# Six experts' rows added by DMA, two scattered by TensorE, and a search whose differences are made one round ahead

## The chip, the cores and the metric

One core of a Trainium2 chip runs the whole program. The metric is the device time of one execution in microseconds (us). The engines are TensorE (PE; its weight loads are PEld), VectorE (DVE), ScalarE (ACT), GpSimd (POOL) and SyncE (SP), which only issues DMAs here. Each works through its own instructions in order, and they wait for each other by semaphores.

## The reference, cut to what matters

The program computes four residual blocks on x (2 x 512 x 128): a cross attention with 16 heads, a mixture of eight experts, a second cross attention, and a mixture of 32 experts with a shared one. The change touches the second block and the start of the third:

```python
def _L0_ffn_ref(x, Ws, bs, W1, b1, W2, b2):       # x: layernorm(x)
    xf = x.reshape(N, D)                          # N = 1024, D = 128
    k = int(CAPACITY_FACTOR * N / E)              # 128 rows for each of E = 8 experts
    route_prob = jax.nn.softmax(xf @ Ws + bs, axis=-1).T
    route_vals, routes = jax.lax.top_k(route_prob, k)
    xin = xf[routes]
    h = jax.nn.gelu(jnp.einsum('ekd,edf->ekf', xin, W1) + b1[:, None, :])
    out = jnp.einsum('ekf,efd->ekd', h, W2) + b2[:, None, :]
    out = out * route_vals[..., None]
    final = jnp.zeros((N, D)).at[routes.reshape(-1)].add(out.reshape(-1, D))
    return final.reshape(B, S, D)
```

Every expert takes the 128 tokens with the highest probability for it, so a token can go to several experts or to none. The result is added to x, normalised, and goes on to the second attention.

## The kernel before, in words

Tokens lie in eight tiles of 128 (T = 8, TB = 4 for each batch entry). The order of the work on each engine is written out by hand.

**The search** (`for k in range(SEARCH)` from L1592). For each expert the 128th largest probability is found bit by bit: ten rounds, three bits each, five on the high half of the number (`high`) and five on the low half (`code`). A round on VectorE makes seven candidates per expert (`cand`, L1601), compares all probabilities with them (`cmp`, L1604), TensorE counts the hits over all tokens by eight matmuls against ones (L1098), and VectorE keeps the candidates with at least 128 hits (L1622) and takes the largest (L1625) as the start of the next round. While TensorE counts, VectorE does small things: `k1T` (L1608), `v1` (L1612), `c1` and `M1` (L1616, L1618) for the second attention, and from the fifth round on `low_weights`, pieces of gate minus its rounded value (L1585), for the last block. TensorE fills its waits with matmuls that nobody reads (`keep_clock`, L897).

**One-hot matrices and fetches.** From the ranks VectorE makes for each expert eight one-hot matrices S (`one_hot`, L1641; from a slot number to a row of the tile). TensorE multiplies them with the row ids and with the probabilities in three bf16 parts (`slots_rows`, L1137), VectorE makes the row numbers `idx` (L1649), GpSimd fetches the expert's 128 rows of z from DRAM (`fetch`, L608), TensorE turns them (L1155), and the expert's two layers follow (`expert_h` L1165, `gelus` L783, `expert_y` L1175). After the last row numbers two reductions make `pv`, the probability of each slot (L1658). Only then does VectorE take the first y: plus bias (L1664), times pv (L1668).

**Back to the tokens.** DE = 5. For experts 0 to 4 GpSimd adds the 128 rows of y to a table in DRAM by an indirect DMA that accumulates (`add_rows`, L620): even experts to `x_rows`, which holds x, odd ones to `s_rows`, which starts as zeros. An addition waits for the previous one to the same table. On GpSimd all eight fetches come first, then the additions. For experts 5 to 7, y is cut in three bf16 parts (L1672 to L1676) and TensorE scatters it by the turned one-hot matrices (`st_turn`, L1147; `scatter`, L1184) to PSUM banks 3 and 4. SP waits for the last addition to `s_rows`, issues its two read DMAs (to `xb`), then waits for the last to `x_rows` and issues two (to `xs`) (L458 to L462). `add_moe` (L1678) adds the scattered part to `xb` and this to `xs`.

**The second attention** follows on TensorE in the order turn_x2(0), raw_scores(0), turn_x2(1), raw_scores(1), turn_probs(0), attend_1(0) (L1264 to L1273), with keep_clock between them. The dictionary `KEEP` says how many matmuls each of these calls has.

## Time and profile before

| | us |
|---|---|
| Median of three timed runs | 234.74 (234.47 to 235.84) |
| The profiled execution, its own time | 236.17 |
| Its span in the profile | 233.7 |
| Mean granted clock of TensorE, share of full | 0.991 |
| TensorE, VectorE, GpSimd, ScalarE busy | 210.4, 177.3, 115.8, 115.4 |

The span is the time from the first to the last record; 2.5 us of the execution's time lie around it. Starts in the rows below are us from the span's start. A clock of 1.00 is 2.4 GHz, 0.50 is 1.2 GHz, and the busy time of TensorE holds the matmuls that only keep the clock. An engine's idle time costs something only where the chain that ended last goes through it.

### The profile page before, as it was taken

What the parts mean: (1) busy time and instruction counts of PE and PEld (TensorE: products, weight loads), DVE (VectorE), ACT (ScalarE), POOL (GpSimd) and SP (SyncE); (2) the same over time, 40 slices, a digit from 0 to 9 for tenths busy, and PEclk for the clock granted to TensorE, in tenths of its full rate; (3) what the DMA queues carried; (4) which work ended last, traced back from release to release, by engine and by line L of the source; (5) the groups of instructions that cost most, each with busy time, mean ns of one, the idle gap of its engine ahead of it and who ended that gap; (6) DMA issues with size and microseconds to landing.
All of it is one profiled execution on the core that took longest, in us unless ns stands there. A gap on an engine that the chain in (4) does not pass through costs nothing.

```text
span 233.7 us, 4177 instructions
## 1 busy us (share of the span) xinstructions
PE 210.4 (90%) x1425; PEld 158.5 (68%) x1425; DVE 177.3 (76%) x551; ACT 115.4 (49%) x230; POOL 115.8 (50%) x135
## 2 busy tenths in 40 slices
PE   7789999999989656889997897889999999999984
PEld 2576688888889322459996655758777777777752
DVE  2699798899862888897865865997999855766674
ACT  2079485465434950006891216569555555444450
POOL 5377759958983000274770241201067767767700
PEclk9999999999999999999999799999999999999999
DMA  4907672000003991011237000000000000001001
GB/s 115 343 25 173 254 289 95 1 4 0 0 0 65 429 359 52 0 36 45 31 29 191 3 0 0 3 1 1 0 0 3 1 0 0 0 12 36 0 0 45
DMA packets 11560, 15.43 MB, mean 66 GB/s; under 512 B 885, under 2 KB 10261, under 8 KB 10901
## 3 DMA queue, kind: packets, MB, share of 16 engines
q1 hardware_dynamic: 10417, 13.81, 18.0%
q0 software_dynamic: 976, 0.85, 2.4%
q10 hardware_dynamic: 148, 0.52, 0.6%
q8 instruction: 11, 0.18, 0.3%
q14 instruction: 8, 0.07, 0.1%
HBM read 12.74 MB, written 2.42 MB: 65 GB/s over the span
## 4 chain that ended last, share of the span: by engine, by line
PE 55%; DVE 24%; DMA 7%; POOL 5%; issue 4%; ACT 3%; DVEq 0%; POOLq 0%; ACTq 0%
PE ps L1294 6%; PE ps L1296 6%; PE ps L1295 6%; PE ps L1349 3%; DMA xs<-in_x_dram 3%; PE ps L1334 3%; PE ps L1346 3%; PE ps L1347 3%; PE ps L1050 3%; PE ps L1165 3%; PE ps L1013 2%; DVE region L1641 2%; DMA x_rows<-region,idx 2%; DVE sm L1511 2%; DVE cmp L1604 2%
## 5 line engine op out<-in xcount | busy, mean ns | idle before, releaser
L641 POOL TENSOR_TENSOR hw_lo<-hw,hw_hi 128x512 fp32r<-128x512 f32 x28 | 35.5, 1293 | 21.8 <-ACT hw_hi L865 21.8
L884 ACT ACTIVATE sg<-ps 128x512 f32<-128x512 f32 x34 | 20.1, 595 | 31.0 <-PE ps L1296 26.4
L1845 DVE TENSOR_TENSOR hw<-region,ps 128x512 f32<-128x512 f32 x32 | 21.1, 686 | 14.7 <-PE ps L1334 13.1
L897 PE MATMUL ps<-ones 128*128 128x512 bf16 x91 | 25.1, 405 | 1.0 <-POOL ones L480 1.0
L1832 DVE TENSOR_TENSOR region<-sg,ps 128x512 f32<-128x512 f32 x34 | 23.1, 681 | 3.0 <-PE ps L1296 2.7
L865 ACT ACTIVATE hw_hi<-hw 128x512 fp32r<-128x512 f32 x32 | 18.9, 623 | 1.9 <-DVE hw L1845 1.8
L1050 PE MATMUL ps<-U,region 128*128 128x128 f32 x160 | 19.2, 275 | 0.2 <-ACT region L725 0.2
L574 POOL TENSOR_TENSOR region<-region,rc 128x1024 f32<-128x1024 f32 x8 | 15.3, 1917 | 8.1 <-DVE rc L1512 8.1
L1050 PEld LDWEIGHTS ps<-U,region 128*128 128x128 f32 x160 | 18.6, 192 | 0.4 <-issue 0.4
L1346 PE MATMUL ps<-hw_hi,dn_lo 128*128 128x512 f32 x34 | 17.2, 506 | 0.0
L725 ACT ACTIVATE region<-ps 128x512 f32<-128x512 f32 x16 | 8.7, 595 | 14.8 <-PE ps L1037 14.8
L503 POOL TENSOR_SCALAR veps<-mv 128x4 f32<-128x4 f32 (+3 forms) x8 | 1.9, 232 | 27.3 <-DVE mv L1409 23.4
L1294 PE MATMUL ps<-z_hi,gate_hi 128*128 128x512 f32 x33 | 13.9, 422 | 0.5 <-DVE xs L1712 0.5
L1349 PE MATMUL ps<-hw_lo,dn_hi 128*128 128x512 f32 x34 | 13.6, 401 | 0.8 <-DVE hw_lo L1850 0.6
L1294 PE MATMUL ps<-z_hi,up_hi 128*128 128x512 f32 x33 | 13.0, 394 | 1.1 <-DVE region L1832 1.1
L897 PEld LDWEIGHTS ps<-ones 128*128 128x128 bf16 x91 | 8.2, 102 | 7.9 <-issue 1.7
L1347 PE MATMUL ps<-hw_hi,dn_hi 128*128 128x512 f32 x34 | 13.4, 395 | 0.0
L775 ACT ACTIVATE wv<-ps 128x128 f32<-128x128 f32 x8 | 2.2, 278 | 22.5 <-PE ps L1155 22.4
L1500 DVE TENSOR_REDUCE mx<-ps 128x12 f32<-128x924 f32 (+1 forms) x16 | 12.5, 780 | 1.1 <-PE ps L1017 1.1
L1511 DVE TENSOR_REDUCE sm<-region 128x16 f32<-128x1232 f32 x8 | 11.4, 1431 | 2.4 <-ACT region L716 2.0
L1504 DVE TENSOR_TENSOR region<-ps,mx 128x924 f32<-128x924 f32 (+1 forms) x16 | 12.8, 800 | 0.5
L1296 PE MATMUL ps<-z_hi,gate_lo 128*128 128x512 f32 x33 | 12.9, 391 | 0.0
(313 smaller groups left out, 551.0 us busy)
## 6 DMA issues: line engine op xcount, KB each, us to landing
w1s<-in_w_dram SPq DMA_DIRECT2D x1, 2048.0 KB, 7.7
w2s<-in_w_dram SPq DMA_DIRECT2D x1, 2048.0 KB, 12.9
dn<-in_down_dram SPq DMA_DIRECT2D x1, 1088.0 KB, 8.8
gs<-in_gate_dram SPq DMA_DIRECT2D x1, 1088.0 KB, 5.0
us<-in_up_dram SPq DMA_DIRECT2D x1, 1088.0 KB, 7.4
wk<-in_w_kv_dram SPq DMA_DIRECT2D x1, 512.0 KB, 4.6
wqT<-in_wq_t_dram SPq DMA_DIRECT2D x1, 512.0 KB, 8.0
xs<-in_x_dram ACTq DMA_DIRECT2D x1, 512.0 KB, 7.3
```

Source lines behind the costliest of these rows:

```text
L641: g.tensor_tensor(hw_lo[:, n % 3, :], hidden(n), hw_hi[:, n % 3, :].bitcast(F32), ALU.subtract)\
L865: a.activation(hw_hi[:, n % 3, :], hidden(n), ACT.Copy).then_inc(hwhi_ready, 1)
L884: a.activation(sg[:, n % 2, :], bank(gate_bank(n)), ACT.Silu).then_inc(sg_ready, 1)
L897: mm(bank(b), ones16[:], ones16[:].unsqueeze(1).broadcast_to([P, 4, P]), start=True, stop=True)
L1050: ins = mm(bank(6 + s, 0, P), pT[:, s, c, :], U[:, b, c, :], start=(c == 0), stop=(c == NC - 1))
L1294: mm(to, hi[:, w], z_hi[:, r], start=True, stop=False)
L1296: return mm(to, lo[:, w], z_hi[:, r], start=False, stop=True)
L1346: mm(bank(6), dn_lo[:, w], hw_hi[:, k, :], start=(c == 0), stop=False)
L1347: mm(bank(6), dn_hi[:, w], hw_hi[:, k, :], start=False, stop=False)
L1349: mm(bank(6), dn_hi[:, w], hw_lo[:, k, :], start=False, stop=(c == CH)).then_inc(dn_done, 1)
L1832: v.tensor_tensor(hu[:, n % NHU, :], sg[:, n % 2, :], bank(up_bank(n)), ALU.mult).then_inc(hu_ready, 1)
L1845: v.tensor_tensor(hw[:, m % NHW, :], hu[:, n % NHU, :], bank(4 + m % 2), ALU.mult).then_inc(hw_ready, 1)
```

## The change

It does five things.

1. **Search.** For rounds other than the first of each half, the comparison is turned round: `pre` = half - digits is made for all seven candidates and all tokens while the counts of the round before run, and the comparison is of `pre` with the last found value. L1601 goes. Numbers are shifted up by BASE so that no difference is negative. The found value is now a sum of kept digits. The first comparisons of both halves use candidates that GpSimd makes at the start.
2. **Low weights.** `low_weights` on VectorE goes. TensorE makes gate and up minus their rounded values in twelve parts (`low_part`: a matmul of -1 times the identity with the rounded weights, one of the identity with the whole), eight in the search in place of keep_clock, two behind the ranks, two between `slots_rows`. ScalarE copies each out (`low_copy`), among its z tiles. `k1T`, `c1`, `M1` go to ScalarE, `v1` to the fifth round.
3. **Early y.** `pv` of an expert is summed directly behind its row number. The bias times pv is made ahead (`bias_rows`), y needs one instruction (`weigh_rows`), and those of experts 0 and 1 stand among the one-hot matrices of expert 7. On GpSimd the additions of experts 0 and 1 stand among the last fetches.
4. **DE = 6.** Six experts' y are added by DMAs, three to each table; two are scattered, part by part, and the order of the scatters changes.
5. **Behind the readback.** `add_moe` becomes `add_rows_back` (xs plus xb, waits for both tables) and then `add_scattered`. TensorE's order is turn_x2(0), raw_scores(0), turn_probs(0), turn_x2(1), attend_1(0), raw_scores(1), with other KEEP counts.

```diff
-CUT = 8
-DE = 5
-KEEP = {"rows": 3, "fetch": 7, "x2": 2, "raw": 0, "turn": 3, ..., "norm3": 14, "zhi": 3}
+LOW = [(0, 3 * c, min(3 * c + 3, 17)) for c in range(6)] + [(1, 3 * c, min(3 * c + 3, 17)) for c in range(6)]
+LOW_AT = 2
+DE = 6
+KEEP = {"rows": 3, "fetch": 7, "x2": 2, "raw": 8, "turn": 1, ..., "norm3": 8, "zhi": 3}
...
@@ gpsimd
-            for e in range(E0):
+            for e in range(6):
                 fetch(e)
-            for e in range(DE):
+            add_rows(0)
+            fetch(6)
+            add_rows(1)
+            fetch(7)
+            for e in range(2, DE):
                 add_rows(e)
...
@@ scalar
+            def low_copy(n):
+                j, c0, c1_ = LOW[n]
+                act.wait_ge(low_done, n + 1)
+                a.activation((gate_lo, up_lo)[j][:, P * c0:P * c1_], bank(n % 2, 0, P * (c1_ - c0)), ACT.Copy)\
+                 .then_inc(gate_split, 1)
...
+            z_tiles(0, 2)
+            for n in range(len(LOW)):
+                low_copy(n)
+                if n == 0:
+                    act.wait_ge(l1m_done, 1)
+                    a.activation(c1[:], bank(5, 256, BJ), ACT.Copy)
+                    a.activation(M1[:], bank(5, 0, BJ), ACT.Copy).then_inc(l1m_ready, 1)
+                if 1 <= n < 4:
+                    z_tiles(2 * n, 2 * n + 2)
...
@@ tensor
+            def low_part(n):
+                j, c0, c1_ = LOW[n]
+                whole, hi = ((gs, gate_hi), (us, up_hi))[j]
+                to, r = bank(n % 2, 0, P * (c1_ - c0)), slice(P * c0, P * c1_)
+                pe.wait_ge(split_hi, j + 1)
+                if n >= 2:
+                    pe.wait_ge(gate_split, n - 1)
+                mm(to, neg_r[:], hi[:, r], start=True, stop=False)
+                mm(to, ident[:], whole[:, r], start=False, stop=True).then_inc(low_done, 1)
...
-                else:
+                elif k < LOW_AT:
                     keep_clock(KEEP["search"], 6)
+                if k >= LOW_AT:
+                    low_part(k - LOW_AT)
...
-                    pe.wait_ge(idx_ready, e - 1)
+                    pe.wait_ge(pv_sum, e - 1)
...
+            scatter(1, DE + 1)
+            keep_clock(KEEP["x2"], 6)
             turn_x2(0)
             keep_clock(KEEP["x2"], 6)
             raw_scores(0)
-            turn_x2(1)
-            keep_clock(KEEP["probs"], 6)
-            raw_scores(1)
             keep_clock(KEEP["raw"], 6)
             turn_probs(0)
+            turn_x2(1)
             keep_clock(KEEP["turn"], 6)
             attend_1(0)
+            raw_scores(1)
             keep_clock(KEEP["norm3"], 6)
...
@@ vector
-                    link(v.tensor_tensor(cnd, cur[:, 0, :].unsqueeze(1).broadcast_to([P, NM, E0]),
-                                         digits[:, k % HALF, :].unsqueeze(2).broadcast_to([P, NM, E0]), ALU.add))
...
+                    v.tensor_tensor(cmp[:], pre[:, k % 2], cur[:, 0, :].unsqueeze(1).unsqueeze(1).broadcast_to([P, NM, T, E0]),
+                                    ALU.is_ge).then_inc(cmp_ready, 1)
...
+                elif k < SEARCH - 1:
+                    link(v.tensor_tensor(pre[:, (k + 1) % 2], half[:].unsqueeze(1).broadcast_to([P, NM, T, E0]),
+                                         digits[:, (k + 1) % HALF].unsqueeze(2).broadcast_to([P, NM, T, E0]), ALU.subtract))
...
+            def bias_rows(e):
+                dve.wait_ge(pv_sum, e + 1)
+                link(v.tensor_scalar(y1[:, e, :], b2s[:, e, :], pv[:, e:e + 1], None, ALU.mult))
...
+            bias_rows(0)
+            one_hot(7, 0, 3)
+            row_numbers(6)
+            weigh_rows(0)
+            one_hot(7, 3, T)
+            bias_rows(1)
+            weigh_rows(1)
+            row_numbers(7)
...
-            def add_moe(b):
+            def add_rows_back(b):
                 r = slice(TB * b, TB * b + TB)
                 dve.wait_ge(s_back, 16 * B)
+                dve.wait_ge(x_back[b], 16)
+                link(v.tensor_tensor(xs[:, r, :], xs[:, r, :], xb[:, r, :], ALU.add))
+
+            def add_scattered(b):
+                r = slice(TB * b, TB * b + TB)
                 dve.wait_ge(sc_done, b + 1)
-                link(v.tensor_tensor(xb[:, r, :], xb[:, r, :], bank(3 + b).rearrange("p (t d) -> p t d", t=TB), ALU.add))
-                dve.wait_ge(x_back[b], 16)
-                v.tensor_tensor(xs[:, r, :], xs[:, r, :], xb[:, r, :], ALU.add).then_inc(x2_ready, 1)
+                v.tensor_tensor(xs[:, r, :], xs[:, r, :], bank(3 + b).rearrange("p (t d) -> p t d", t=TB), ALU.add)\
+                 .then_inc(x2_ready, 1)
...
-            add_moe(0)
+            add_rows_back(0)
+            add_scattered(0)
             stats_of(0, TB, x2_ready, 1)
-            add_moe(1)
+            add_rows_back(1)
             scores_of(0)
+            add_scattered(1)
             stats_of(TB, T, x2_ready, 2)
```

## Rows read from the trace of the kernel before

**Rows 1.** The page's shares of the chain that ended last, by engine.
```profile
PE 55%; DVE 24%; DMA 7%; POOL 5%; issue 4%; ACT 3%; DVEq 0%; POOLq 0%; ACTq 0%
```

**Rows 2.** VectorE in the search, grouped by shape: busy us, mean ns, idle before.
```profile
L1604 DVE TENSOR_TENSOR cmp<-high,cand 128x448 bf16<-128x448 uint16 x5 | 2.0, 391 | 0.2
```

**Rows 3.** The chain that ended last, one round and the end: start us, us, what.
```profile
79.55 0.23 DVE cand L1601
...
79.80 0.40 DVE cmp L1604
...
80.24 0.40 PE ps L1098 x8
...
81.21 0.23 DVE cand L1601
...
95.03 0.20 DVE ge L1627
```

**Rows 4.** GpSimd's timeline from the last fetch on: start us, us, operation, idle before.
```profile
111.04 0.94 POOL L608 DMA_INDIRECT wqT<-z_rows,idx  x1 [1.19 <-DVE idx L1649]
112.28 1.63 POOL L620 DMA_INDIRECT x_rows<-region,idx  x1 [0.31 <-issue]
...
116.45 1.55 POOL L620 DMA_INDIRECT x_rows<-region,idx  x1 [0.65 <-issue]
...
120.74 1.64 POOL L620 DMA_INDIRECT x_rows<-region,idx  x1 [0.65 <-issue]
```

**Rows 5.** The chain that ended last, from the last addition to the second attention.
```profile
120.74 4.48 DMA x_rows<-region,idx
...
125.23 2.75 DMA xs<-x_rows
...
128.08 0.70 DVE xs L1684
...
128.91 0.64 PE ps L1224 x4
...
134.82 0.44 PE ps L1237 x4
```

**Rows 6.** TensorE's timeline: float32 and rounded matmuls, clock-keeping, the last scatters.
```profile
16.94 1.01 PE L1013 MATMUL ps<-M,zT 128*128 128x462 f32 x2 [0.50 <-ACT zT L675]
...
29.93 0.37 PE L1016 MATMUL ps<-M_lo,zq_hi 128*128 128x462 f32 x1
...
83.80 0.81 PE L897 MATMUL ps<-ones 128*128 128x512 bf16 x3
...
123.38 3.52 PE L1184 MATMUL ps<-yp,region 128*128 128x128 bf16 x60
```

**Rows 7.** VectorE's timeline: row number of expert 5 and eight one-hot matrices.
```profile
106.97 0.22 DVE L1649 TENSOR_SCALAR idx<-ps 128x1 int32<-128x1 f32 x1
107.11 1.39 DVE L1641 TENSOR_SCALAR region<-slot_no,slot 128x128 bf16<-128x128 bf16 x8
```

**Rows 8.** SP's queue: both halves of the first readback.
```profile
121.84 0.91 SPq L462 DMA_DIRECT2D xb<-s_rows  x2
```

**Rows 9.** DMA issues between 80 and 130 us: median us to landing.
```profile
wqT<-z_rows,idx POOLq DMA_INDIRECT x8, 2.5
x_rows<-region,idx POOLq DMA_INDIRECT x3, 3.6
s_rows<-region,idx POOLq DMA_INDIRECT x2, 3.4
```

**Rows 10.** Windows of 1 us: engines' busy us, granted clock, DMA share, GB/s.
```profile
127.00:128.00 1.00, 0.00 (x0) 0.00 (x0) 0.03 (x1) 0.00 (x0) 0.00 (x0) 1.00 1.07 322
...
130.00:131.00 1.00, 0.77 (x5) 0.78 (x6) 0.97 (x4) 0.17 (x1) 0.74 (x2) 0.80 0.00 0
...
133.00:134.00 1.00, 1.00 (x5) 0.56 (x3) 0.97 (x4) 0.48 (x2) 0.00 (x0) 0.50 0.00 0
```

**Rows 11.** ScalarE's timeline: the exponentials of the second attention, first half.
```profile
133.90 0.46 ACT L805 ACTIVATE p<-p 128x308 f32<-128x308 f32 x1 [0.52 <-DVE p L1700]
```

More of the change, by code:

```diff
@@ L33 @@
 SEARCH, HALF = 10, 5
-FIRST_LO, ABOVE = 1, 40000
+BASE, FIRST_LO, ABOVE = 7 << 12, 1, 40000
 NM = 7
@@ L46 @@
 CATCH_UP = 14
-CUT = 8
-DE = 5
-KEEP = {"rows": 3, "fetch": 7, "x2": 2, "raw": 0, "turn": 3, "start": 8, "context": 2, "softmax": 8, "search": 3, "ranks": 9, "probs": 2, "norm3": 14, "zhi": 3}
+LOW = [(0, 3 * c, min(3 * c + 3, 17)) for c in range(6)] + [(1, 3 * c, min(3 * c + 3, 17)) for c in range(6)]
+LOW_AT = 2
+DE = 6
+KEEP = {"rows": 3, "fetch": 7, "x2": 2, "raw": 8, "turn": 1, "start": 8, "context": 2, "softmax": 8, "search": 3, "ranks": 9, "probs": 2, "norm3": 8, "zhi": 3}
 NHU, NHW = LEAD + 3, 3
@@ L763, in _ @@
             load_table(ACT.Gelu_apprx_tanh)
+            act.wait_ge(l1k_done, 1)
+            a.activation(k1T[:], bank(3, 0, BJ), ACT.Identity, bias=cl[:, 5:6]).then_inc(l1k_ready, 1)
             for whole, hi, name in ((gs, gate_hi, "gate"), (us, up_hi, "up")):
@@ L766, in _, with z_tiles @@
                 a.activation(hi[:], whole[:], ACT.Copy).then_inc(split_hi, 1)
[L767 to L770 removed]
+            def low_copy(n):
[3 more added lines that the diff above has]
+                 .then_inc(gate_split, 1)
+            def z_tiles(t0, t1):
+                for t in range(t0, t1):
+                    a.activation(z[:, t, :], xs[:, t, :], ACT.Identity, bias=nmr[:, t:t + 1], scale=rstd[:, t:t + 1])\
+                     .then_inc(zn_ready, 1)
+            act.wait_ge(nmr_ready, 1)
+            z_tiles(0, 2)
[7 more added lines that the diff above has]
+                    z_tiles(2 * n, 2 * n + 2)
             def rows_turned(e):
@@ L1141, in st_turn @@
             def st_turn(e):
-                pe.wait_ge(pv_sum, 2)
+                pe.wait_ge(pv_sum, E0)
                 if e > DE:
@@ L1179, in scatter @@
             def scatter(b, e):
-                pe.wait_ge(yp_ready, e - DE + 1)
-                for t in range(TB):
-                    for part in range(3):
+                for part in range(3):
+                    pe.wait_ge(yp_ready, 3 * (e - DE) + part + 1)
+                    for t in range(TB):
                         ins = mm(bank(3 + b, P * t, P), ST[:, e - DE, TB * b + t, :], yp[:, e - DE, part, :],
@@ L1189, in _ @@
             slots_rows(0)
-            keep_clock(KEEP["rows"], 6)
+            low_part(10)
             slots_rows(1)
-            keep_clock(KEEP["rows"], 6)
+            low_part(11)
             slots_rows(2)
@@ L1214, in _ @@
                     scatter(0, DE)
-            scatter(0, DE + 1)
+            for e in range(DE + 1, E0):
+                scatter(0, e)
             scatter(1, DE)
-            scatter(1, DE + 1)
-            scatter(0, DE + 2)
-            scatter(1, DE + 2)
             def turn_x2(b):
@@ L1678, in add_moe @@
-            def add_moe(b):
+            bias_rows(0)
[6 more added lines that the diff above has]
+            row_numbers(7)
+            bias_rows(2)
+            bias_rows(3)
+            for e in range(2, E0):
+                weigh_rows(e)
+                if e + 2 < E0:
+                    bias_rows(e + 2)
+            def add_rows_back(b):
                 r = slice(TB * b, TB * b + TB)
```

153 lines of the change are left out of this document (69 added, 84 removed).

## The prediction

> **What bounds the kernel now.** I read first the shares of the chain that ended last: TensorE carries 55% of the span, VectorE 24%, DMAs 7%, GpSimd 5% [rows 1]. Most of TensorE's part lies in the last expert stage, which the change leaves alone, so I followed the chain through the stage of the first experts. It has three pieces. From 77.9 to 95.0 us it is the ten rounds of the threshold search, where VectorE and TensorE take turns and nothing overlaps [rows 2, 3]. From 97 to about 117 it changes between one-hot matrices (VectorE) and expert matmuls (TensorE). From 117 to 128 it is neither: GpSimd adds y rows to two tables in DRAM, each addition waiting for the one before it on the same table, and at the end both tables are read back [rows 4, 5]. TensorE finishes its scatter at 126.9 and then stands still until 128.91 [rows 5, 6]. So the end of this stage is set by the DMA chain, and what is won ahead of it counts only as far as it starts that chain earlier.
>
> **The search.** A round takes 81.21 - 79.55 = 1.66 us: candidates 0.23, comparison 0.40, counts on TensorE 0.40, then threshold and reduction, and about 0.02 to 0.05 between each [rows 3]. The change removes the candidates from nine rounds: 9 x (0.23 + 0.02) = 2.3 us. The op before the reduction has two tensor sources now, as the candidates have, and one afterwards; I bound this by nothing and by 0.03 less, ten times: 0 to 0.3. I take 2.4 us (2.3 to 2.6). In their place comes a subtraction of 448 16-bit elements behind the comparison. Its nearest row is the comparison itself, 0.391 [rows 2]; it starts some 0.31 after the comparison's start and is done at 0.72, the counts come back at 0.87. It is hidden by 0.15; were it at one element per 1 ns, it would stick out by 0.1 a round. The copies for k1T, v1, c1 and M1 go to other places at no cost; they were under the counts too.
>
> On TensorE a low part replaces three clock-keeping matmuls (0.81 with the pipeline's fill) [rows 6]. It is one rounded matmul of 384 columns (under the 0.37 with fill that one of 462 takes) and one float32 matmul of 384: 462 take 1.01 with fill, so 0.8 at most [rows 6]. Together 0.8 to 1.1 from 0.22 after the counts' start; the next counts come 1.4 after it. Cover remains, 0.1 to 0.4. ScalarE evacuates each part in about 0.5 and has 1.4 per round; its z tiles come out 3 to 4 us later than before, and the store of z still lands far ahead of the first gather. The VectorE subtractions of low weights that go (sixteen; six in the search) were in waits already: nothing gained on the path.
>
> **One-hot matrices and fetches.** All starts 2.4 earlier. Each expert's sum of pv now follows its row number: 0.14 by the spacing of two issues (106.97 to 107.11) [rows 7]. Only where VectorE is the slower side do they show: two or three of them, 0.3. So the first six experts run 2.2 ahead of before. TensorE then saves one turning of S (0.45), and the last y is some 3.2 ahead, since no scatter stands before it. The waits on pv_sum in slots_rows stand ahead of in-order TensorE work, but the sum is made 0.14 behind the row number, before S is complete: nothing.
>
> **The additions.** The first one started at 112.28, after all fetches [rows 4]. Now y of expert 0 is weighed between the one-hots of expert 7. Expert 6's one-hots ended at 107.11 + 5 x 0.17 = 108.0 [rows 7], so 105.8 afterwards; then bias 0.3, three one-hots 0.5, row number and sum 0.27, weighing 0.3: 107.1, and 0.27 later GpSimd starts: 107.4. It then works without a break: addition 1.63, gap 0.3, fetch 0.94, gap 0.3 [rows 4]. Fetch 6 at 109.3, addition 1 at 110.5, fetch 7 at 112.4, addition 2 at 113.7. Additions to one table start 4.2 apart (112.28, 116.45, 120.74) [rows 4], so addition 4 starts at 117.9, addition 3 between them at 115.6, and addition 5, the new one, 1.63 + 0.3 after addition 4: 119.9. Fetches 6 and 7 are delayed behind two additions; they land 2.5 us after their start [rows 9], at 111.8 and 114.9, and expert rows 7 are wanted near 116.1. Cover 1.1.
>
> So the last addition starts 0.8 before that of the kernel before (119.9 against 120.74), though everything ahead of it is 2.2 to 5 earlier. Addition 4 landed after 4.48, while the readback of the other table ran beside it [rows 5, 8]; the median is 3.6 for x_rows, which holds this slow one, and 3.4 for s_rows [rows 9]. Addition 5 has nothing beside it: 3.5, landing at 123.4 (3.4 to 4.5 as bounds).
>
> **The readback.** SP reads s_rows first, then x_rows, in order. Before, the s table was finished early, was read under the last addition, and only x was left: issued at 125.23, first half there 2.75 later [rows 5]. Now the last addition goes to the s table, so x_rows, complete at 121.5, stands queued behind that wait. All four reads go out after 123.4. The two s issues take 0.91 on SP [rows 8], then the first x half cannot be there before 2.75: 127.1 at the least. One MB at 322 GB/s [rows 10] is 3.2 us from about 124.6, the first x half is three quarters of it: 127.0, and with ramp and receipt up to 128.3. I take 127.7: 0.3 less than the 128.0 of before.
>
> **After the readback.** Before, xb plus the scattered part was made while waiting, and one addition of 0.70 followed [rows 5]. Now add_rows_back (0.70) and add_scattered (0.70) both come behind the readback, though the scatter ended at about 122: +0.7. TensorE's last scatter ends at 123.4, keep-clock at 123.8, and turn_x2(0) starts at 129.3: 5.5 us of standing still instead of 2.0. The clock had dropped once already: with 2.0 us idle behind the scatters (ended 126.9) [rows 5, 6] the granted clock was 0.80 in 130 to 131 and still at the lower level, 1.2 GHz, in 133 to 134 [rows 10]. I expect 1.2 GHz from the first transposes on: they took 0.64 at full clock, so +0.3, and the two keep-clock matmuls behind them now outlast ScalarE's copy: +0.1. raw_scores(0) ran at 1.2 GHz before too.
>
> The Trainium skill (TensorE: Matmul & The Clock Gate, section on HAM oscillation) says that a kernel whose TensorE waits for DMAs between groups of matmuls is set back to half clock in each wait and pays the warm-up every time. The trace agrees as to the drop [rows 10]; by that rule the change, with a longer wait, would make this stretch slower, and that rival stands below with its own price.
>
> Against it: raw_scores(1) and turn_x2(1) leave the path. turn_probs(0) started at 134.82 although ScalarE's exponentials ended at 134.36 [rows 5, 11]: 0.46 gained, if the eight new keep-clock matmuls are done by then. Later loops are unchanged.
>
> **Sum**, at attend_1(0): readback -0.3, second addition +0.7, cold transposes +0.4, new order -0.45: +0.35. On the profiled execution (236.17, span 233.7) that gives 236.5; the three timed runs have their median at 234.74, 1.4 lower, and I put the difference on that: 235.1 us. Its own range is 234.0 to 236.3. A measurement here can tell about 1% (2.35 us) from no change.
>
> **Rivals.**
> *The gain comes through* (0.20). The DMA chain follows on landing alone (3.5 instead of 4.2 per pair, -0.7 on addition 4), reads overlap well (127.1 instead of 127.7, -0.6), and the clock holds (-0.4, and raw_scores(0) at full speed another -0.5), with the order's -0.45 as taken. Then 235.1 - 2.2 to 2.7, about 232.4 to 232.9, and a bit less if the expert stage's 2.6 is carried whole: 232.3. For it: the experts really end 2.2 to 2.6 earlier. Against it: 4.2 is seen twice.
> *The clock stays low* (0.15), the slower side. It decides if TensorE is still at 1.2 GHz when raw_scores(0) ends, near 132.7, and for 3 us more. Then the eight keep-clock matmuls take 8 x 0.43 = 3.4 instead of 1.7 (three take 0.81 with fill at full clock [rows 6]) and hold turn_probs(0) to 136.1 or beyond, +0.7; its transposes and attend_1(0) cost 0.4 and 0.9 more: 235.1 + 2.0 = 237.1 to 237.4. For it: 5.5 us idle, and the clock needed until 134 last time after a start at 128.9. Against it: work is dense from 129.3 on.
> *The last landing is slow anyway* (0.11): 4.48 is a matter of the last addition and not of the reads beside it. +1.0: 236.1.
> *The change does not do what it says* (0.04): a low part holds the counts or the subtraction isn't hidden; the 2.4 are eaten, the additions start 2.4 later: 237.5.
>
> **How the numbers follow.** Forecast 0.50, others as given. Over 1% faster lies only in the first rival: 0.20. Over 1% slower: the clock and the void change, 0.15 + 0.04 = 0.19. Within 1%: 0.50 + 0.11 = 0.61. The range goes from 232.6, where part of the first rival is left out, to 237.2.
>
> **What would show it.** Ten rounds in 14.6 to 14.8 us with the subtraction inside the counts; the first addition near 107.4, the sixth near 119.9; four reads issued after 123.4 and none before; two VectorE additions of 0.70 behind the first x half; TensorE idle over 5 us ahead of turn_x2(0) and a granted clock of 0.5 from there; turn_probs(0) directly behind the exponentials. It is wrong if x_rows is back before 127, if the additions start closer than 4.2, or if the counts wait for a low part.

## The result, and the profile after

The changed kernel takes 237.69 us (median of 4 runs, 237.35 to 238.50), the kernel before 234.87 (4 runs): ratio 1.0129, interval 1.0099 to 1.016. It is slower, above the forecast (235.1) and above the range (232.6 to 237.2). Its profiled execution took 237.35 us, with a span of 235.6 against 233.7.

The shares of the chain that ended last (the pieces of work that the end of the program waited for) hardly move: TensorE 2 points more than in [rows 1], VectorE one less.

```profile
PE 57%; DVE 23%; DMA 7%; POOL 5%; issue 4%; ACT 3%; SPq 0%; DVEq 0%; POOLq 0%; ACTq 0%
```

The chain in the search, one round and the stall of another (start us, us, what), against [rows 3]:

```profile
79.12 0.40 DVE cmp L1640
...
79.57 0.39 PE ps L1137 x8
79.97 0.03 issue
80.00 0.02 DVEq L1651
80.02 0.05 issue
80.06 0.23 DVE best L1652
...
80.61 0.40 DVE cmp L1640
...
82.98 0.02 DVEq L1651
83.00 0.41 issue
```

The subtraction for the next round, on VectorE's timeline, is over at 79.82, before the counts:

```profile
79.43 0.39 DVE L1649 TENSOR_TENSOR pre<-high,digits 128x448 uint16<-128x448 uint16 x1
```

The candidates are gone. A round takes 80.61 - 79.12 = 1.49 instead of 1.66. But between the end of the counts (79.97) and `best` (80.06) there are now three pieces, 0.10 us, with a row DVEq (VectorE's queue taking a semaphore wait). The fourth round stands still for 0.41 there. From the second round on the counts start 0.05 behind the end of each comparison, where before they started 0.04 to 0.05 behind it, so the low parts do not hold them.

GpSimd's timeline (start us, us, operation, idle before), against [rows 4]:

```profile
108.20 1.63 POOL L620 DMA_INDIRECT x_rows<-region,idx  x1 [1.22 <-DVE region L1693]
110.14 1.00 POOL L608 DMA_INDIRECT wqT<-z_rows,idx  x1 [0.30 <-issue]
111.44 1.59 POOL L620 DMA_INDIRECT s_rows<-region,idx  x1 [0.30 <-issue]
113.33 0.99 POOL L608 DMA_INDIRECT wqT<-z_rows,idx  x1 [0.30 <-issue]
114.63 1.57 POOL L620 DMA_INDIRECT x_rows<-region,idx  x1 [0.30 <-issue]
116.51 1.56 POOL L620 DMA_INDIRECT s_rows<-region,idx  x1 [0.30 <-DVE region L1693]
118.67 1.55 POOL L620 DMA_INDIRECT x_rows<-region,idx  x1 [0.61 <-DVE region L1693]
120.67 1.55 POOL L620 DMA_INDIRECT s_rows<-region,idx  x1 [0.44 <-issue]
```

The first addition comes 4.1 us earlier than in [rows 4], the last only 0.07 earlier. The profile puts the wait of the fifth addition (118.67) down to the y that VectorE finished at 118.29. That one is expert 5's; the y of expert 4, which this addition takes, was done at 116.40, and its other condition is the landing of the third addition (114.63).

The chain from the last addition on, against [rows 5]:

```profile
120.67 3.29 DMA s_rows<-region,idx
...
124.97 3.61 DMA xs<-x_rows
...
128.70 0.70 DVE xs L1732
...
129.43 0.70 DVE xs L1737
...
130.17 1.11 PE ps L1266 x4
...
132.14 1.82 PE ps L1272 x8
133.96 2.78 PE ps L924 x8
136.74 0.46 PE ps L1279 x4
```

SP's queue, the four reads:

```profile
124.02 0.91 SPq L462 DMA_DIRECT2D xb<-s_rows  x2
124.97 1.05 SPq L462 DMA_DIRECT2D xs<-x_rows  x2
```

Windows of 1 us (engines' busy us, granted clock, DMA share, GB/s), against [rows 10]:

```profile
126.00:127.00 1.00, 0.00 (x0) 0.00 (x0) 0.00 (x0) 0.00 (x0) 0.00 (x0) 1.00 1.07 309
127.00:128.00 1.00, 0.00 (x0) 0.00 (x0) 0.00 (x0) 0.00 (x0) 0.00 (x0) 1.00 1.12 315
...
129.00:130.00 1.00, 0.00 (x0) 0.00 (x0) 0.97 (x2) 0.00 (x0) 0.00 (x0) 0.57 0.00 0
130.00:131.00 1.00, 0.83 (x4) 0.83 (x5) 0.96 (x5) 0.00 (x0) 0.00 (x0) 0.50 0.00 0
...
133.00:134.00 1.00, 1.00 (x6) 0.90 (x6) 0.00 (x0) 0.00 (x0) 0.25 (x1) 0.50 0.00 0
...
136.00:137.00 1.00, 1.00 (x8) 0.59 (x7) 0.96 (x3) 0.46 (x1) 0.00 (x0) 1.00 0.00 0
```

TensorE's timeline, its first work behind the readback (in brackets the idle time before it):

```profile
130.17 1.11 PE L1266 MATMUL ps<-ident,xs 128*128 128x128 f32 x4 [5.12 <-DVE xs L1737]
```

Four reads now lie in a row behind the last landing; both VectorE additions follow; TensorE has stood still for 5.12 us, runs at 1.2 GHz (0.50) in 130 to 131 and in 133 to 134, and at 2.4 GHz again in 136 to 137; and the eight keep-clock matmuls (L924 x8) take 2.78 and end last on the chain, 0.26 behind the exponentials, as ScalarE's timeline has them:

```profile
136.02 0.46 ACT L832 ACTIVATE p<-p 128x308 f32<-128x308 f32 x1 [4.10 <-DVE p L1754]
```

**A measure without upstream noise.** The search's first comparison starts at 78.13 before and 77.55 after, and between 77.5 and 79.1 over all profiled executions of this study. All kernels with the new search are alike up to there, and they spread as widely. So I compare four stretches behind it: to the first addition, from there to the last addition, to turn_x2(0), to attend_1(0). Behind attend_1(0) the distance between the changed kernel and the one before stays at 1.9 us. Starts in us, and the sum of the stretches against before:

| kernel | comparison | first add. | last add. | turn_x2(0) | attend_1(0) | stretches | sum, against before |
|---|---|---|---|---|---|---|---|
| before | 78.13 | 112.28 | 120.74 | 128.91 | 135.94 | 34.15, 8.46, 8.17, 7.03 | 57.81 |
| after | 77.55 | 108.20 | 120.67 | 130.17 | 137.88 | 30.65, 12.47, 9.50, 7.71 | 60.33, +2.52 |
| e1 | 77.90 | 108.55 | 120.94 | 131.88 | 138.92 | 30.65, 12.39, 10.94, 7.04 | 61.02, +3.21 |
| e2 | 78.12 | 108.77 | 121.15 | 129.97 | 137.68 | 30.65, 12.38, 8.82, 7.71 | 59.56, +1.75 |
| e3 | 77.51 | 108.17 | 120.50 | 129.83 | 137.66 | 30.66, 12.33, 9.33, 7.83 | 60.15, +2.34 |
| e4 | 78.10 | 108.75 | 119.28 | 128.11 | 135.15 | 30.65, 10.53, 8.83, 7.04 | 57.05, -0.76 |
| e5 | 77.60 | 107.32 | 120.64 | 130.56 | 138.27 | 29.72, 13.32, 9.92, 7.71 | 60.67, +2.86 |
| e6 | 78.32 | 111.85 | 119.93 | 129.37 | 137.54 | 33.53, 8.08, 9.44, 8.17 | 59.22, +1.41 |
| e7 | 78.20 | 107.92 | 118.49 | 126.31 | 133.13 | 29.72, 10.57, 7.82, 6.82 | 54.93, -2.88 |
| e8 | 78.21 | 112.39 | 120.51 | 128.81 | 135.09 | 34.18, 8.12, 8.30, 6.28 | 56.88, -0.93 |
| e9 | 77.75 | 107.47 | 119.83 | 128.69 | 137.29 | 29.72, 12.36, 8.86, 8.60 | 59.54, +1.73 |
| e10 | 79.07 | 108.77 | 119.54 | 127.10 | 133.80 | 29.70, 10.77, 7.56, 6.70 | 54.73, -3.08 |
| e11 | 77.83 | 108.46 | 120.76 | 131.14 | 138.18 | 30.63, 12.30, 10.38, 7.04 | 60.35, +2.54 |
| e12 | 77.69 | 108.32 | 118.65 | 126.61 | 133.42 | 30.63, 10.33, 7.96, 6.81 | 55.73, -2.08 |
| e13 | 78.93 | 112.44 | 120.49 | 128.41 | 135.22 | 33.51, 8.05, 7.92, 6.81 | 56.29, -1.52 |
| e14 | 77.90 | 108.53 | 119.01 | 126.80 | 133.47 | 30.63, 10.48, 7.79, 6.67 | 55.57, -2.24 |
| e15 | 77.90 | 108.52 | 120.91 | 129.75 | 137.45 | 30.62, 12.39, 8.84, 7.70 | 59.55, +1.74 |

For the change the stretches say: 3.50 won up to the first addition, 4.01 lost between first and last, 1.33 lost in the readback, 0.68 lost behind it: +2.52, close to the 2.8 of the medians. One gain lies ahead of all stretches: the first candidates, which VectorE made in 0.26 before the first comparison, are made elsewhere. Over the table the sum and the measured ratio times 234.87 agree within 1 us, but for e8, e12 and e13, where they are 1.3 to 1.4 apart: one execution stands there for a median.

### The profile page after: what moved, and what is told of

Same layout as the page of the kernel before. It is cut to its first block, busy times and chain, and to the rows that moved or that the text cites. A ratio compares the mean times of both kernels' runs of the same rounds, so it can differ in the third digit from the quotient of the medians.

```text
span 235.6 us, 4134 instructions
## 1 busy us (share of the span) xinstructions
PE 213.8 (91%) x1391; PEld 161.7 (69%) x1391; DVE 170.8 (72%) x533; ACT 120.5 (51%) x245; POOL 118.3 (50%) x137
## 4 chain that ended last, share of the span: by engine, by line
PE 57%; DVE 23%; DMA 7%; POOL 5%; issue 4%; ACT 3%; SPq 0%; DVEq 0%; POOLq 0%; ACTq 0%
PE ps L1337 6%; PE ps L1338 6%; PE ps L1339 6%; PE ps L1392 3%; DMA xs<-in_x_dram 3%; PE ps L1209 3%; PE ps L1377 3%; PE ps L1389 3%; PE ps L1390 3%; PE ps L1077 3%; PE ps L924 2%; PE ps L1040 2%; DVE region L1672 2%; PE ps L1219 2%; DVE sm L1554 2%
## 5 line engine op out<-in xcount | busy, mean ns | idle before, releaser
L924 PE MATMUL ps<-ones 128*128 128x512 bf16 x53 | 17.1, 461 | 1.0 <-POOL ones L480 1.0
L1543 DVE TENSOR_REDUCE mx<-ps 128x12 f32<-128x924 f32 (+1 forms) x16 | 12.5, 780 | 1.0 <-PE ps L1044 1.0
L1338 PE MATMUL ps<-z_lo,gate_hi 128*128 128x512 f32 x33 | 12.9, 391 | 0.0
L1338 PE MATMUL ps<-z_lo,up_hi 128*128 128x512 f32 x33 | 12.9, 390 | 0.0
## 6 DMA issues: line engine op xcount, KB each, us to landing
w2s<-in_w_dram SPq DMA_DIRECT2D x1, 2048.0 KB, 12.5
```

What stands on the lines that cost most here:

```text
L924: mm(bank(b), ones16[:], ones16[:].unsqueeze(1).broadcast_to([P, 4, P]), start=True, stop=True)
L1338: mm(to, hi[:, w], z_lo[:, r], start=False, stop=False)
```

## The experiments

Each "e" number is a kernel; the ratio is to the kernel before on the same chip, and the brackets hold its 95% interval. The kernel before has medians of 234.83 to 235.96 on the chips of the experiments, so two experiments are compared by their ratios rather than by their medians. Keep-clock matmuls are also called fillers. If not said otherwise, the base is the changed kernel.

**e1: keep TensorE busy over the readback.** Theory: the clock costs about 1.2 us. Rival: it costs nothing that ends last.

```
             scatter(1, DE + 1)
-            keep_clock(KEEP["x2"], 6)
+            keep_clock(24, 6)
```

> Edit: 24 instead of 2 clock-keeping matmuls between the last scatter and turn_x2(0); nothing else. Theory clock (the long idle ahead of the readback drops TensorE to 1.2 GHz and this costs time until 136): granted clock 1.00 from 124 to 140, turn_x2(0) again 0.64 instead of 1.11 us, raw_scores(0) about 1.2 instead of 1.8, turn_probs(0) at the end of the exponentials; attend_1(0) starts 1.0 to 1.4 us earlier than in the changed kernel, total about 236.4. Rival (the path there is VectorE and DMA, the clock only shows on filler): total unchanged within 0.4 us, at 237.7.

Measured: 238.24 us, ratio 1.0133 (1.0046 to 1.022). The clock held. TensorE's timeline (L1266 transposes, L1272 raw scores):

```profile
131.88 0.66 PE L1266 MATMUL ps<-ident,xs 128*128 128x128 f32 x4 [1.70 <-DVE xs L1737]
...
133.23 1.11 PE L1272 MATMUL ps<-M,zT 128*128 128x77 f32 x8 [0.26 <-ACT zT L739]
134.18 1.89 PE L924 MATMUL ps<-ones 128*128 128x512 bf16 x8
```

The last stretch falls from 7.71 to 7.04: that, 0.67, is what 1.2 GHz costs here; the whole stretch is at a granted clock of 1.00. But the stretch before grew by 1.44. SP's queue shows where:

```profile
124.30 0.91 SPq L462 DMA_DIRECT2D xb<-s_rows  x2
125.26 2.56 SPq L462 DMA_DIRECT2D xs<-x_rows  x2
```

Issuing the two x reads took 2.56 us, against 1.05 in the changed kernel, and the first half came 5.03 after its issue. The gain of 1.0 to 1.4 that the theory had did not come; why the issue was slow is open.

**e11: the same with 18.** Is the slow issue bad luck of one program?

```
-            keep_clock(KEEP["x2"], 6)
+            keep_clock(18, 6)
```

> The changed kernel with 18 keep-clock matmuls, not 2, behind the last scatter: they end near 128.7, turn_x2(0) starts near 130.2. Theory (clock low from 129 on costs 0.9 between the first VectorE addition and turn_probs; with 24 the gain was eaten by a readback 1.4 later, which belongs to that program and not to the clock): clock 1.00, turn_probs(0) at 135.8, total 236.6 to 237.0. Rival (a longer TensorE stream slows the readback each time): readback leg over 4.5 again and total 237.7 or more.

Measured: 238.45, ratio 1.0124 (1.0066 to 1.0182); the x issues took 2.10, the third stretch 10.38, the fourth 7.04 again. The rival holds as to the fact: with a long filler behind the scatters the readback is slow, twice out of two. Its cause stays open.

**e2: x first.** Is the queue order on SP what costs?

```
-            for w, (table, tile, back) in ((1, (s_rows, ...)), (0, (x_rows, ...))):
+            for w, (table, tile, back) in ((0, (x_rows, ...)), (1, (s_rows, ...))):
```

> Edit: SP waits for and reads x_rows first and s_rows second. Theory queue (x_rows, complete near 122, stands behind the wait for the last addition, so that four reads follow it): x is read under the last addition, after it only two reads, the first VectorE addition starts near 127.3 instead of 128.7; total 1.2 us less, 236.5. Rival (the reads share the DMA engines with the last addition, whose landing then takes 4.5 instead of 3.3 as it did in the kernel before): landing 1.2 later, total gain under 0.3 us, 237.4 to 237.7.

Measured: 237.08, ratio 1.0114 (1.0012 to 1.0216). The x reads leave at 122.63, the s reads at 124.70; third stretch 8.82, 0.68 less. In the trace the order is worth 0.7 and no more, since xs + xb needs both tables; the ratio is too wide to tell it from the changed kernel's. The rival's slow landing did not come here: the last addition took 3.53.

**e3: the scattered sum merged into xb, under the readback, as before the change.**

```
-    dve.wait_ge(x_back[b], 16)
-    link(v.tensor_tensor(xs[:, r, :], xs[:, r, :], xb[:, r, :], ALU.add))
+    dve.wait_ge(sc_done, b + 1)
+    link(v.tensor_tensor(xb[:, r, :], xb[:, r, :], bank(3 + b)..., ALU.add))
...
-    dve.wait_ge(sc_done, b + 1)
-    v.tensor_tensor(xs[:, r, :], xs[:, r, :], bank(3 + b)..., ALU.add)
+    dve.wait_ge(x_back[b], 16)
+    v.tensor_tensor(xs[:, r, :], xs[:, r, :], xb[:, r, :], ALU.add)
```

> Edit: the scattered part is added to xb first, as soon as s_rows is back, and this sum to xs when x_rows is back (the order of the kernel before). Theory (the second VectorE addition of 0.70 us came onto the path): s_rows is back about 1 us ahead of the first half of x_rows, so the first addition is hidden, turn_x2(0) starts 0.6 to 0.7 us earlier; total 237.0. Rival (s_rows comes back with x_rows, all four reads end together): gain under 0.2.

Measured: 237.74, ratio 1.0124 (1.008 to 1.0168). One addition of 0.70 left the path, the x leg was 4.04 instead of 3.61: third stretch 9.33, 0.17 less. With six additions the merge alone buys nothing that can be measured.

**e15: both, with x first and the scattered sum added to it while s is still coming.** The swap of e2, and in the order of e3 `x_back` and `sc_done` ahead of the first addition, `s_back` ahead of the second.

> The changed kernel, six experts by DMA, with x_rows read first and the scattered sum added to it while s_rows is still on its way. Theory (queue order 0.6, one VectorE addition 0.7, the rest of the loss is the sixth addition itself and the clock): first VectorE addition near 127, second at 128.5, turn_x2(0) at 129.2, clock 0.5 from there, total 236.3 to 236.6, still slower than before. Rival (the order of the reads and the second addition are the whole loss): 235.0.

Measured: 237.63, ratio 1.0115 (1.003 to 1.02). VectorE's timeline:

```profile
125.99 0.69 DVE L1732 TENSOR_TENSOR xs<-xs,ps 128x512 f32<-128x512 f32 x1 [2.69 <-DMA xs<-x_rows]
129.00 0.69 DVE L1737 TENSOR_TENSOR xs<-xs,xb 128x512 f32<-128x512 f32 x1 [2.33 <-DMA xb<-s_rows]
```

x is ready 3 us ahead, yet the s table, behind the sixth addition, comes at 129.0. turn_x2(0) starts 0.5 later than the theory had it. Here the last addition did land late, after 4.30, with the x reads issued at 122.25, 1.3 behind its start; the changed kernel's took 3.29 with no read beside it. The median is 1 us above what the theory expected. Order and second VectorE addition are not the whole loss: the rival (235.0) falls.

**e4: five experts by DMA, three scattered; all else as changed.**

```
-DE = 6
+DE = 5
...
-            scatter(1, DE + 1)
+            for e in range(DE + 1, E0):
+                scatter(1, e)
```

> Edit: DE = 5, so five experts are added by DMA and three scattered, with early y, low parts, search and order as in the changed kernel. Theory (the sixth addition and what hangs on it is the loss): the fifth addition starts at 118.7, x_rows lands at 122.0 to 123.1, s_rows was read before it, x is back at 125 to 126 instead of 128.6; the scatter of three experts ends near 125.5 and now ends with it; turn_x2(0) near 127 to 127.5 instead of 130.2, idle of TensorE under 2 us; total about 234 to 234.7. Rival (three experts' scatters on VectorE and TensorE end last): turn_x2(0) not before 128.5, total 236 or more.

Measured: 234.88, ratio 0.9986 (0.9949 to 1.0024): 2.8 us less than the changed kernel by the medians, 3.4 by the ratios. The last addition comes 1.9 earlier in the second stretch (12.47 to 10.53), the s reads run under its landing, and with the three scatters TensorE idles for only 1.07, and the transposes take 0.66 at full clock. SP's queue and TensorE's timeline:

```profile
120.39 0.91 SPq L462 DMA_DIRECT2D xb<-s_rows  x2
...
128.11 0.66 PE L1266 MATMUL ps<-ident,xs 128*128 128x128 f32 x4 [1.07 <-DVE xs L1738]
```

One line of the change carries its whole loss. The rest of the change, by itself, is as fast as the kernel before.

**e5: one wait per round.** The step counter that a later wait goes by is raised without waiting at once:

```
-    link(v.tensor_tensor(pre[:, (k + 1) % 2], half..., digits..., ALU.subtract))
+    steps[0] += 1
+    v.tensor_tensor(pre[:, (k + 1) % 2], half..., digits..., ALU.subtract).then_inc(dve_step, 1)
```

> Edit: the subtraction in the search still signals, but VectorE no longer waits for it by itself ahead of the counts; the next linked instruction's wait covers it. Theory wait (a second wait ahead of the counts' wait costs 0.07 us in each round with a subtraction, since VectorE's queue takes it up only when it stands in front): from counts to the next op 0.02 instead of 0.10, round 1.40 to 1.42 instead of 1.49, ge 0.6 us earlier after the first comparison (15.3 instead of 15.9), total 0.6 less than the changed kernel if the rest shifts along: about 237.1. Rival (the 0.10 is TensorE's semaphore, delayed by the low part's matmuls): rounds unchanged at 1.49, total unchanged.

Measured: 237.75, ratio 1.0109 (1.0076 to 1.0142). The same pieces of the chain:

```profile
79.10 0.40 DVE cmp L1640
...
79.94 0.02 issue
79.96 0.23 DVE best L1654
...
80.52 0.40 DVE cmp L1640
```

The DVEq row is gone, the round is 1.42, the stall of 0.41 is gone too: first comparison to `ge` 15.00 instead of 15.93. The first addition comes 0.93 earlier, and nothing is left of it at the last (second stretch 13.32), as GpSimd's timeline says:

```profile
118.78 1.55 POOL L620 DMA_INDIRECT x_rows<-region,idx  x1 [1.61 <-DMA x_rows<-region,idx]
```

The fifth addition waited 1.61 for the landing of the third and started 5.04 after it (113.74). In the changed kernel 4.04 lay between them, and in e9 below, which has the single wait too, 4.08. So in this execution the spread of one landing took the 0.93. The ratios (1.0109 and 1.0129) are too near each other, for their intervals, to tell a gain of 0.9 us from none.

**e6: the old tail and the old order on GpSimd under the new search.** DE = 5, fetches first, the merge of e3, the orders and keep-clock counts of before.

```
-            for e in range(6):
-                fetch(e)
-            add_rows(0)
...
+            for e in range(E0):
+                fetch(e)
+            for e in range(DE):
+                add_rows(e)
...
+            raw_scores(0)
+            turn_x2(1)
+            raw_scores(1)
+            turn_probs(0)
```

> Edit: search, low parts, pv and bias as in the changed kernel; DE = 5, all fetches ahead of the additions, merging, order and clock-keeping of the second attention as in the kernel before. Theory (the front part gains 1.5 us at the slots and the tail alone loses 4): additions, readback and all behind come 1.2 to 1.5 earlier than in the kernel before; total 233.3 to 233.7. Rival (part of the loss lies in the low parts or the early pv): total 234.5 or more.

Measured: 237.46 (5 runs, 235.67 to 237.80), ratio 1.0078 (1.0038 to 1.0118), 4 us above the theory and inside the rival's "234.5 or more", though nothing in the trace points at the low parts. Its first comparison to first addition is 33.53, only 0.6 less than before: with all fetches ahead, GpSimd starts adding after the eighth fetch. Of the 0.97 that the search won behind its first comparison 0.35 is gone by then, about what the prediction gave the new pv sums (0.3). The x leg (from the issue of the x reads to the first half's arrival) took 4.42 though almost no data moved behind 127 (20 GB/s from 127 to 128); TensorE idled for 2.67 and the clock fell to 0.50:

```profile
129.37 1.12 PE L1262 MATMUL ps<-ident,xs 128*128 128x128 f32 x4 [2.67 <-DVE xs L1734]
```

This program's readback is as unexplained as that of e1.

**e8: eight keep-clock matmuls ahead of turn_x2(0) in the kernel before.**

```
+            keep_clock(8, 6)
             turn_x2(0)
```

> Edit in the kernel before: eight clock-keeping matmuls in its 2.0 us of idling ahead of turn_x2(0). Theory clock (the drop from 130.6 to 134 comes from that idling and costs time): granted clock 1.00 through 129 to 134, raw_scores(0) about 1.1 instead of 1.67, total 0.5 to 0.8 less: 234.1 to 234.4. Rival (the clock is not what ends last there): total within 0.2 of the kernel before.

Measured: 235.41, ratio 1.0019 (0.9995 to 1.0043). The clock is 1.00 throughout this stage and the last stretch 6.28 instead of 7.03, but the median does not move. The dip of [rows 10] costs 0.75 in a trace and nothing that the median shows. One reason is on record. Of the 67 runs of the kernel before on the four chips of the experiments, 38 have a mean granted clock of 0.997 or more, against 0.991 in its profiled execution. So more than half can hold no dip of that size, and there is little for e8 to remove. All four runs of the changed kernel have 0.983 to 0.985.

**e7, e9, e10, e12: what beats both.** e7 is e4 with e3's merge, e5's single wait, and more keep-clock matmuls:

```
-KEEP = {..., "raw": 8, ..., "norm3": 8, ...}
+KEEP = {..., "raw": 15, ..., "norm3": 12, ...}
```

> Edit: the changed kernel with one wait in the search, DE = 5, the scattered part merged ahead of the readback, 15 instead of 8 clock-keeping matmuls ahead of turn_probs(0) and 12 instead of 8 ahead of the transposes of z. Theory (with five additions the early y pays; the clock dip from 136 to 142 in the run with DE = 5 came from TensorE's 1.5 us of idling ahead of turn_probs(0) and ate the rest): x back near 125.8, turn_x2(0) near 127, granted clock 1.00 throughout, total 232.0 to 233.0. Rival (the scatters of three experts end last, at 126.4 for the second half, or another idle stretch drops the clock): total 234 or more.

Measured: 232.92, ratio 0.9893 (0.9848 to 0.9938). The others take one part back each: e9 the sixth addition (DE = 6), e10 the counts (8 and 8), e12 the two waits.

> The fastest kernel so far (five experts by DMA, one wait per round, scattered sum merged early, 15 keep-clock matmuls behind the raw scores), with the one difference that six experts go by DMA. Theory (the sixth addition is what the change costs: one more start-to-start of 1.9 to 2.4, and the readbacks of s_rows queue behind it, so that four reads of 256 KB share the queues where two did): turn_x2(0) 4 us later than there (126.3 -> 130.2), the clock down for want of anything on TensorE between 124.4 and 130, total 236.5 to 237.5, ratio to before 1.009. Rival (the search's double wait and the late merge are what costs): 233.5.

> The fastest kernel so far with the changed kernel's keep-clock counts put back (8 behind the raw scores, 8 at norm3, where it has 15 and 12). Theory (the counts of e7 only keep the clock up after turn_probs and are worth about 1 us): clock falls somewhere in 133 to 142 as in the run with five experts, total 233.7 to 234.3. Rival (the merge and the one wait alone carry the 2 us that e7 is ahead of the plain five-expert kernel): 232.9.

> The fastest kernel so far with the second wait of each search round back. Theory (0.9 us in the search, of which the accumulating chain lets most pass with five experts, since its first addition sets the others): 233.5 to 233.8. Rival (the chain waits for the table's own landing and hides it, as with six experts): 232.9.

Measured: e9 237.86, ratio 1.0098 (1.0057 to 1.0139); e10 233.10, 0.9869 (0.9815 to 0.9923); e12 233.08, 0.9858 (0.9805 to 0.9912). Counts and single wait are worth nothing that can be measured; the sixth addition costs 2% (e9 against e7), and five additions with the merge are 1.1 to 1.4% faster than before. What these kernels have and e4 (0.9986) has not is the merge, since either of the other two edits can be left out (and e14 below does without both). With five additions the merge pays: third stretch 8.83 in e4, 7.56 to 7.96 in e7, e10 and e12. TensorE's timeline in e12:

```profile
125.83 0.59 PE L924 MATMUL ps<-ones 128*128 128x512 bf16 x2
126.61 0.66 PE L1266 MATMUL ps<-ident,xs 128*128 128x128 f32 x4 [0.18 <-DVE xs L1738]
...
128.90 3.40 PE L924 MATMUL ps<-ones 128*128 128x512 bf16 x15
```

The same view in e9:

```profile
128.69 1.11 PE L1266 MATMUL ps<-ident,xs 128*128 128x128 f32 x4 [4.38 <-DVE xs L1739]
...
132.28 3.89 PE L924 MATMUL ps<-ones 128*128 128x512 bf16 x15
```

With five, the three scatters and two keep-clock matmuls reach to 0.18 us before the transposes. With six, TensorE is idle for 4.38, transposes at half clock, and its fifteen keep-clock matmuls start 3.4 later: 8.60 in the last stretch instead of 6.81.

**e13: late additions.** e12 with all fetches ahead of the first addition (the edit of e6 on GpSimd). **e14: old order** of the tail, with e3's merge and DE = 5 (the edit of e6 on TensorE, ScalarE and VectorE).

> The fastest kind (five experts by DMA, scattered sum merged under the readback, 15 keep-clock matmuls behind the raw scores; two waits per round as in the changed kernel), with all eight fetches issued ahead of the first addition, as in the kernel before. Theory (the two tables take one addition each per 4.2 us at best, so a first addition 3.3 later moves the last one, since y of the fourth and fifth expert are no longer what it waits for): last addition at 119.9 instead of 118.65, total 234.0 to 234.4. Rival (the last addition waits for the last y anyway): 233.1.

> As the changed kernel with five experts by DMA and the merge, and the order of TensorE, ScalarE and VectorE behind the readback as in the kernel before (turn_x2(1) and raw_scores(1) ahead of turn_probs(0), no keep-clock matmuls behind raw_scores(0)). Theory (the new order is worth the 0.46 that turn_probs(0) stood behind them, and a little for the clock): 233.6 to 234.2. Rival (the order is what carries the fast variants, as the earlier run with the old tail suggests): over 236.

Measured: e13 235.22, ratio 0.999 (0.9951 to 1.0028); e14 233.41, 0.9917 (0.9883 to 0.995). So the gain of the five-addition kernels needs the early additions as well as the merge: without either it is gone (e13, e4). The stretches explain 0.72 of the 1.81 us between e13 and e14; e13 also began its search 1.03 later in its profiled execution, and whether that is so in all its runs is not known. With early additions the tail's order carries nothing that shows: e14 is as fast as e12 within the intervals. For late additions this does not follow. e13 differs from e6 in the tail alone (its order, and its keep-clock counts, with two of them ahead of turn_x2(0)), and it is 0.9% faster, beyond both intervals. In the traces the x leg is 3.01 against 4.42, and TensorE, idle for less, keeps its clock:

```profile
128.41 0.65 PE L1262 MATMUL ps<-ident,xs 128*128 128x128 f32 x4 [0.67 <-DVE xs L1734]
```

Whether the order, the counts or the readback of that program is the cause is open.

## Why the prediction was wrong, by its own steps

Two steps failed. The gain of the search was sized at 2.4 us and came out at 1.2, because the subtraction, counted as free, brings a wait of its own. And TensorE was taken to be back at full clock when raw_scores(0) ends; it was at 1.2 GHz until 135 (0.50 in the windows). A third point, the execution that the forecast started from, is argued below and not shown.

**What bounds the kernel: right.** What is won ahead of the DMA chain counts only as far as it starts that chain earlier. 3.50 won up to the first addition left the last one 0.51 later in relation to the search.

**The search: the term was mis-sized.** 2.4 was forecast, 16.90 - 15.93 = 0.97 came from the first comparison to `ge`, and 0.26 more from the first candidates, made elsewhere. The failed step is that a hidden subtraction costs nothing. It is hidden (over some 0.15 before the counts, as forecast), but it has a wait of its own: the next instruction now waits for the subtraction and for the counts, and the chain has a row for the first of them. Eight rounds at 0.07 and one stall of some 0.36 are 0.92, and e5 gave back 0.93. (The aside that one element per ns would stick out by 0.1 does not come out of its own numbers: 0.31 + 0.45 is 0.76, under 0.87.) The first addition was forecast 29.3 behind the first comparison of before (107.4 - 78.13), or 29.5 behind a first comparison that starts earlier by the candidates' 0.26; it came 30.65 behind its own. That the total would have been lower by the missing 0.9 is not shown: e5 and e12 against e7 see no difference in the medians.

**One-hot matrices, additions: right in the mechanism.** The forecast had 12.5 from first to last addition; it was 12.47. The last two starts on x_rows lay 4.04 apart (forecast 4.2). The landing of the sixth, forecast 3.5, was 3.29. The reading behind it holds up: the last addition landed after 3.2 to 3.4 in the six traces where no read ran beside it, and after 4.05 to 4.5 in the nine five-addition traces, where the s reads did. (These two groups also differ in the table that the last addition goes to; on the same table as the first group, with the x reads beside it, it took 3.53 in e2 and 4.30 in e15.) So what the readback loses by no longer running under the landing is partly given back by the landing.

**The readback: right in kind, 0.3 short.** Four reads behind the last landing; the first x half was forecast 4.3 behind it and came after 4.63. The windows show the transfer near the 322 GB/s that the forecast used: 309 and 315 GB/s in 126 to 128. The Trainium skill (DMA: Bandwidth & Descriptors, section on queues, rings and completion order) says that each DMA engine consumes the descriptors of a ring in order. The trace fits this and does not prove it: x, issued 0.95 behind s, came 3.61 after its issue, and 2.75 where it was alone [rows 5], and a shared bandwidth would look the same.

**After the readback: the step that chose the clock.** The second addition was +0.7 as forecast. The clock was named as a rival, 0.15, priced at 237.1 to 237.4, and decided by one point: whether TensorE is at 1.2 GHz when raw_scores(0) ends and for 3 us more. It was, from 130 to 136. The keep-clock matmuls held turn_probs(0) to 136.74, 6.57 behind the first transposes, where the rival had 6.8 (136.1 - 129.3). What spoke against it, "work is dense from 129.3 on", did not help: in before the clock fell after 2.0 us of idling [rows 5, 10] and stayed low for over 3, and after 5.12 of idling it stayed low for nearly 6 behind the first transposes. The drop was in the rows. The price was taken too high, though: by e1 and e11 the whole last stretch is 0.67 longer for the clock, transposes at half clock included, where the rival had 2.0 and more on top of 0.4 for them. The keep-clock matmuls held it by 0.26 and not 0.7, and attend_1(0) ran at full clock again.

**The order of the tail.** -0.45 was forecast; e14, which undoes it with five additions, measures as fast, and its last stretch (6.67) is no longer than e12's (6.81). No gain was seen there, and with six additions the order was not tried by itself.

**The sum.** Forecast at attend_1(0): +0.35. Measured: +2.52 from the first comparison on, less the 0.26 won ahead of it, +2.26. The difference of 1.9 is 1.1 for the search and what follows up to the first addition, 0.1 for additions and readback together, and 0.7 for the clock and the order. By the medians the miss is larger: +2.8 against +0.35, so about 0.6 more. The forecast put 1.4 between the profiled execution of before and its medians and carried it over to the changed kernel. That one stands 0.34 below its own median in its trace. A likely part of this is the clock: the profiled execution of before holds a dip that costs 0.75 by e8, more than half of its other runs have a mean clock too high for such a dip, and all runs of the changed kernel have the low mean clock of its trace. No trace of an execution of before without the dip shows this directly.

**What made it slower than before** was the sixth addition, which the forecast had priced within its sum and not by itself. By the ratios it costs 3.4 us without the merge (e4) and 4.8 with it (e7 against e9). By the stretches, of e4 and the changed kernel and of e7 and e9: 1.9 and 1.8 for the addition, 0.7 and 1.0 for the readback that can no longer run under it, 0.7 and 1.8 for the last stretch, where the clock is low with six.

**Open:** why the x leg takes 4.42 in e6, against 2.6 to 3.0 in the other kernels with five additions; why it spreads from 3.6 to 4.1 with six; why long fillers go with slow issues on SP and a leg of 4.6 to 5.0; what sets the start of the search in a program; where the clock fell in the executions that were not profiled.

## What to carry to other kernels

Where a serial chain of DMAs ends a stage, count its links before its head start: an early first link is worth what the last link moves, and one more link also pushes the readbacks that used to hide under it. A part that pays in one arrangement can be worth nothing in another: the merge did nothing with six additions and was needed with five. Look at what stays busy during the readback; work taken from TensorE there (one scatter fewer) can cost its clock just when the next stage starts, and keep-clock matmuls behind the wait then stretch and hold the path. Compare variants by stretches that begin at one common event, not by absolute times of two traces.

## What the runs showed of the hardware

- A wait for a second semaphore ahead of a VectorE instruction cost 0.07 to 0.08 us a time, though its condition had been met (rounds of 1.49 against 1.42 in e5). In all eleven profiled kernels that have it, the fourth round also stood still for 0.41, and in the four with a single wait (e5, e7, e9, e10) it did not.
- Accumulating DMAs of 128 rows to one DRAM table, each waiting for the landing of the one before, had their last two starts 3.9 (e12) to 4.35 us (e10) apart, and once 5.04 (e5).
- The last of them landed after 3.2 to 3.4 us with no read beside it (3.29 in the changed kernel) and after 4.05 (e13) to 4.5 us (before) with two reads of 256 KB beside it; with the x reads beside it, 3.53 (e2) and 4.30 (e15).
- Reads of 256 KB, two alone, had their first half 2.6 (e10) to 3.0 us (e13) after the issue, and 4.42 in e6; as third and fourth behind two others 3.6 to 5.0.
- Two read issues on SP, 0.91 to 1.05 us otherwise, took 2.56 and 2.10 in the two programs with 24 and 18 fillers on TensorE at that time.
